# Four layers of a graph network on one core: the hops' matrix chunks fetched by GpSimd's indirect gathers in place of SyncE's transfers

**Trace summary.** One profiled execution on the slowest core, in us unless ns is written; L12 is line 12 of the kernel. 1 busy time (PEld: TensorE's weight loads), 2 busy tenths in 40 slices (PEclk: granted clock), 3 DMA queues, 4 the chain that ended last, 5 costly groups with the idle time before them and its releaser, 6 DMA issues.

```text
span 8127.5 us, 137608 instructions
## 1 busy us (share of the span) xinstructions
PE 5770.1 (71%) x42680; PEld 4290.0 (53%) x42681; DVE 4730.8 (58%) x10441; ACT 1533.6 (19%) x4319; POOL 4842.6 (60%) x5107
## 2 busy tenths in 40 slices
PE   3666777666757766676664877777767787777777
PEld 2566666666636666665664322222245555555555
DVE  5787888888848788888885000000045555555555
ACT  2111111111131111111110000000033333333333
POOL 0777777777627777777775111111047777777776
PEclk6656555666666565656665998999966666666666
DMA  5444444544544445444443999999923333332332
GB/s 192 77 81 83 83 81 80 84 81 82 88 152 83 82 81 83 83 79 83 81 81 106 407 426 403 426 403 426 427 71 81 81 81 82 82 81 81 81 82 69
DMA packets 795032, 1177.45 MB, mean 145 GB/s; under 512 B 617420, under 2 KB 645485, under 8 KB 766911
## 3 DMA queue, kind: packets, MB, share of 16 engines
q1 hardware_dynamic: 624379, 931.36, 37.4%
q0 software_dynamic: 164496, 230.86, 14.4%
q10 hardware_dynamic: 5684, 9.22, 0.4%
HBM read 919.30 MB, written 258.34 MB: 145 GB/s over the span
## 4 chain that ended last, share of the span: by engine, by line
POOL 40%; DMA 20%; issue 19%; PE 14%; DVE 5%; DVEq 1%; ACT 1%; ACTq 0%; POOLq 0%; SPq 0%
POOL arena L525 24%; POOL arena L557 15%; DMA arena<-B_d 13%; DMA arena<-tab,idx 5%; PE ps L949 5%; PE ps L1002 4%; PE ps L931 2%; DVE ps L1334 1%; DVE arena L1337 1%; DVE arena L1335 1%; PE ps L899 1%; PE ps L1029 1%; DMA tab<-arena 1%; DMA emb_d<-pair 1%; DVE pair L1298 0%
## 5 line engine op out<-in xcount | busy, mean ns | idle before, releaser
L525 POOL DMA_INDIRECT arena<-tab,idx x3232 | 3058.2, 946 | 1166.2 <-issue 1118.6
L557 POOL DMA_INDIRECT arena<-tab,idx x1664 | 1594.6, 958 | 646.0 <-issue 637.8
L949 PE MATMUL ps<-arena 128*128 x6656 | 1370.6, 392 | 852.1 <-DMA arena<-tab,idx 768.4
L949 PEld LDWEIGHTS ps<-arena 128*128 128x128 f32 x6656 | 1309.1, 301 | 925.7 <-issue 924.4
L931 PE MATMUL ps<-arena 128*64 128x98 f32 x15872 | 1346.6, 346 | 455.7 <-DVE arena L1337 448.5
L931 PEld LDWEIGHTS ps<-arena 128*64 128x64 f32 x15872 | 1138.3, 204 | 610.7 <-DVE arena L1337 552.1
L1002 PE MATMUL ps<-arena,ev 128*64 128x512 f32 (+1 forms) x4836 | 1106.2, 604 | 362.5 <-DMA arena<-B_d 274.5
L1002 PEld LDWEIGHTS ps<-arena,ev 128*64 128x64 f32 x4836 | 392.3, 143 | 1076.1 <-issue 738.1
L1335 DVE TENSOR_TENSOR arena<-arena,ps 128x784 f32<-128x784 f32 x992 | 957.3, 965 | 0.0
L1334 DVE TENSOR_TENSOR ps<-arena,ps 128x512 f32<-128x512 f32 x992 | 683.5, 689 | 431.2 <-PE ps L931 431.1
L548 POOL DMA_INDIRECT ev<-emb_d,dvI x186 | 175.9, 946 | 1271.0 <-PE ps L1002 1028.1
(11 more groups left out here) (241 smaller groups left out, 4120.2 us busy)
## 6 DMA issues: line engine op xcount, KB each, us to landing
arena<-B_d SPq DMA_DIRECT2D x186, 3136.0 KB, 24.8
B_d<-arena SPq DMA_DIRECT2D x248, 784.0 KB
arena<-tab,idx POOLq DMA_INDIRECT x4896
arena<-rel_d SPq DMA_DIRECT2D x208, 256.0 KB
tab<-arena SPq DMA_DIRECT2D x26, 1024.0 KB, 3.9
arena<-rec_d SPq DMA_DIRECT2D x63, 257.5 KB
attr_s<-arena SPq DMA_DIRECT2D x13, 512.0 KB, 3.1
arena<-attr_s SPq DMA_DIRECT2D x208, 32.0 KB
```

Source lines behind the costliest of these rows:

```text
L525: pool.indirect_dma_start(ring[:, at:at + D], None, table, bass.IndirectOffsetOnAxis(ap=idx[:, k % R, u:u + 1], axis=0)).then_inc(gather_o ...
L557: pool.indirect_dma_start(gat[:, r, k * 2 * D:(k + 1) * 2 * D], None, tab3, bass.IndirectOffsetOnAxis(ap=idx[:, r, k:k + 1], axis=0)).then ...
L949: ins = pe.matmul(ps[6 + r % 2][:, k * D:(k + 1) * D], S[:, r % 2, k, :], ring[:, bass.ds(at[k], D)], start=True, stop=True)
```

**Starting point.**

| What | Value |
|---|---|
| time, median of 3 runs | 8117.16 us (8117.09 to 8119.75) |
| the profiled execution | 8129.75 us, span 8127.5 us |
| TensorE matmuls, busy | 5770.1 us (71% of the span) |
| VectorE, busy | 4730.8 us (58%) |
| GpSimd, busy | 4842.6 us (60%) |
| the hops' matmuls, L1002 | 1106.2 us busy, 362.5 us idle before them, 274.5 of it released by chunks of `B_d` |
| one small gather of the hops, L548 on GpSimd | 946 ns, 186 of them |
| chunks of `B_d`, SyncE's queue | 186 of 3136.0 KB, 24.8 us from issue to landing (median) |

**Computes.**

```python
def _spmm(edge_vals, edge_index, x):
    dst, src = (edge_index[0], edge_index[1])
    msgs = edge_vals[:, None] * x[src]
    return jax.ops.segment_sum(msgs, dst, num_segments=x.shape[0])
emb = all_emb
acc = all_emb
for _ in range(n_layers):            # n_layers = 3
    emb = _spmm(edge_vals, edge_index, emb)
    acc = acc + emb
return acc / jnp.float32(n_layers + 1)
```

**Change tried.** SyncE brings only the first four chunks of the first hop. GpSimd fetches every other chunk by one indirect DMA of 128 rows of `B_d`, by a column of row numbers (`rowI`), and signals on `row_in`. The small gathers run four chunks ahead in place of eight and are issued by the same loop: at a hop's start four of them, then, after each chunk's matmuls, first the matrix gather of the chunk four further on and behind it that chunk's small gather.

```diff
+        rowI = sb("rowI", [P, NCH], I32)
...
+        row_in = [sem(f"row_in{u}") for u in range(BUFS)]
...
             sp.wait_ge(s_["l1_done"], 1)
-            for m in range(NH):
-                for c in range(NCH):
-                    u = m * NCH + c
-                    wait(sp, s_["hop_mm"], u - BUFS + 1)
-                    sp.dma_start(Bb[:, u % BUFS, :], B_d[c * P * COLS:(c + 1) * P * COLS].rearrange("(p x) -> p x", p=P)).then_inc(b_in[u % BUFS], 16)
+            for c in range(BUFS):
+                sp.dma_start(Bb[:, c, :], B_d[c * P * COLS:(c + 1) * P * COLS].rearrange("(p x) -> p x", p=P)).then_inc(b_in[c], 16)
...
+            rows_of_B = B_d.rearrange("(n x) -> n x", x=COLS)
+
+            def hop_rows(u):
+
+                pool.indirect_dma_start(ev[:, u % EVS, :], None, emb_d,
+                                        bass.IndirectOffsetOnAxis(ap=dvI[:, u % NCH:u % NCH + 1], axis=0)).then_inc(ev_in[u % EVS], 16)
+
             for m in range(NH):
                 pool.wait_ge(s_["emb_out"], 16 * (m + 1))
+                for c in range(BUFS):
+                    hop_rows(m * NCH + c)
                 for c in range(NCH):
                     u = m * NCH + c
-                    wait(pool, s_["hop_mm"], u - EVS + 1)
-                    pool.indirect_dma_start(ev[:, u % EVS, :], None, emb_d,
-                                            bass.IndirectOffsetOnAxis(ap=dvI[:, c:c + 1], axis=0)).then_inc(ev_in[u % EVS], 16)
+                    pool.wait_ge(s_["hop_mm"], u + 1)
+                    if u + BUFS < NH * NCH:
+                        n = (u + BUFS) % NCH
+                        pool.indirect_dma_start(Bb[:, u % BUFS, :], None, rows_of_B,
+                                                bass.IndirectOffsetOnAxis(ap=rowI[:, n:n + 1], axis=0),
+                                                bounds_check=NCH * P - 1, oob_is_err=False).then_inc(row_in[u % BUFS], 16)
+                    if c + BUFS < NCH:
+                        hop_rows(u + BUFS)
...
-                    pe.wait_ge(b_in[u % BUFS], (u // BUFS + 1) * 16)
+                    if u < BUFS:
+                        pe.wait_ge(b_in[u], 16)
+                    else:
+                        pe.wait_ge(row_in[u % BUFS], u // BUFS * 16)
...
+            dve.tensor_copy(rowI[:], stepV[:, 0:NCH])
```

**After the run.** The edit hardly moved the run time (+0.13%).

The changed kernel took 8128.91 us (median of 20 runs, 8120.99 to 8138.96) beside 8117.98 us for the kernel before (20 runs, 8110.57 to 8130.29): ratio 1.0013, 95% interval 1.0007 to 1.0019, which is 6 to 15 us slower. Whole executions scatter by 10 us either way, so single traces are compared by the length of one stretch that both have: from the first write of the embedding (`emb_d<-pair`) to the first operation of the layer norm behind the hops. Before it ran from 4456.76 to 5909.35 us, 1452.59 us; after, from 4450.44 to 5911.38 us, 1460.94 us. That is +8.35 us.

A forecast was written before the change was run, and what follows sets the result against it. The prediction took the DMA engines to bound the three hops, with the steady rate unchanged and about +5 us at the turns between hops: 8117 + 5 = 8122 us, range 8090 to 8190.

The forecast's parts named there:

- The steady pace: In the three hops, the rate of chunk transfers was taken as unchanged, since large rows leave little to a descriptor's cost.
- The issue is hidden by the chunks already waiting: In the hops, transfers wait about three chunks deep, 24.8 us from issue to landing, so one's slower start is hidden.
- The price of a hop's start: At turns between hops, small gathers behind prefetched chunks and an issue about 1 us longer: 1 to 3 us each, +5 together.
- The strongest way to a slower end: Software-queue rows in the hops carry a fixed cost, some 85 ns each: +125 us, about 8245 us; any slower end 0.32.

**Why the prediction was right.**

The prediction was that nothing much happens: 8122 us, most likely within 0.2%, because the bytes and the buffers stay and only the issuer changes. The kernel took 8128.91 us, 0.13% more than before. Of that, 8.35 us lie in the stretch of the three hops, the three passes over the matrix. The main cause is that GpSimd starts the first refill of each hop (the first chunk asked for once the hop's own matmuls have freed a buffer) later, at the one place where the DMA engines have nothing else to do: the first bytes came 2.81 us behind the second chunk's first matmul in place of 1.27 us, 1.54 us a hop and 4.6 us in all. With SyncE fetching only that first refill, three transfers of 182, it was 1.26 us again. The second cause is the small gathers, asked for later and in the queue of the large ones. They cost 1.09 us inside each hop, 3.3 us in all, and 1.5 us at the second of the two turns between hops. About 1 us was given back ahead of the first hop and in the first chunks' matmuls.

**The steady pace stays.** It was said that large rows leave little to the cost of a descriptor and that the engines' byte rate sets the pace. That held: four chunks took 30.4 us in both kernels, and the engines moved 426 GB/s before and 425 after. The Trainium skill, "DMA: Bandwidth & Descriptors", section "Bandwidth", lists 425 GB/s for a transfer of 16 MB issued from GpSimd; the trace agrees with its 425, for gathers of 3136 KB that follow one another without a gap.

**The issue is hidden by the chunks already waiting.** It was said that a slower start of one transfer doesn't show while three others wait. That held, and was shown by a delay: 3.1 us added before each of 182 gathers, 570 us in all, made the hops' stretch 9.6 us longer, once 3.2 us a hop. With only two buffers the cover is gone, and the kernel with GpSimd's gathers took 8602.4 us where SyncE's transfers took 8400.9.

**The price of a hop's start was mis-sized.** The sum was +5 us, from an issue about 1 us longer and small gathers that stand behind chunks fetched ahead, 1 to 3 us on each hop. The stretch of the hops grew by 8.35 us, inside the 3 to 9 us that these bounds add up to but above the 5 that was chosen. The issue's part was 1.54 us a hop, not 1: GpSimd's instruction began 0.79 us later than SyncE's, counted from the second chunk's first matmul (1.09 against 0.30 us), and from there the first bytes took 0.75 us longer (1.72 against 0.96 us). The Trainium skill, "DMA: Bandwidth & Descriptors", section "Latency and other measured facts", gives about 1 us to the first byte on GpSimd's path and about 0.6 us on SyncE's, 0.4 us apart; the trace, counted from the start of the issuing instruction, shows a wider gap, 0.75 us.

**A term was left out.** The small gathers were expected to cost only at the turns. They cost inside the hops: from the refill's first bytes to the last chunk a hop took 446.3 us in place of 445.2, and 445.2 again with the small gathers issued eight chunks ahead. Some 0.5 us of it falls on the last four chunks (30.4 us in place of 29.9); where the rest falls was not taken apart. With late small gathers but SyncE's chunks in a queue of their own it was 445.8 us, so about half goes with the late request and half with the shared queue. At the turns, where the whole of it was expected, 1.6 us were lost in two. That the forecast of +5 us came near 8.35 is thus in part luck: the place that it priced lost little, and one that it did not price lost 3.3 us.

**Why one turn lost time and the other did not.** From the last chunk's first matmul to the next hop's first the changed kernel took 33.8 us at both turns, since the small gather there waits for the chunks fetched ahead, as was predicted. The kernel before took 33.75 and 32.35 us. Its first turn was as long because the last chunk's 26 matmuls took 7.3 us there at a granted clock of 0.77, against 5.6 us at full clock in the next hop, so the result was ready 1.7 us later.

**The strongest way to a slower end was not there.** A fixed cost of 85 ns a row had been read from the early gathers of 5696-byte rows and would have given 125 us. Rows cut to 6272 bytes showed 6 ns a row at most: the stretch grew by 25.6 us for 24 more rows per engine and chunk, 182 times. That early stretch was slow for another reason; contention with its other transfers was named as one and was not tried.

**Still open.** With both the first refill by SyncE and the small gathers eight ahead, a hop up to its last chunk was still 0.75 us longer than before (454.83 against 454.08 us), though the refill by SyncE alone had given back 1.55 us a hop and the early small gathers alone 1.06. Why the two do not add was not tried.

**What to carry to other kernels.**

Where a queue of transfers is deep, as with the four buffers here, who issues them and how fast hardly matters; look for the places where the queue runs empty, and price a slower issuer there, once each. Something small that shares a queue with something large lands behind it (22.6 us from issue to landing here, 6.7 us in a queue of its own); look for the places where it is waited for. Before two stretches of a few microseconds are compared, see whether the same matmuls ran at the same granted clock in both: one chunk at a lower clock was worth 1.7 us, as much as the effects sought here. A consumer that walks the same data several times should turn round at the end: with the hops back and forth the kernel took 0.9957 of its time before, more than anything about the issuer was worth with four buffers.

**What the runs showed of the hardware that was not expected.**

- The write of 1664 KB of the embedding took 15.2 us with matrix chunks waiting in the engines' queues, about 11 us at the first hop's start, and 5.4 us when the second hop reused the chunks in the buffers and nothing else was in flight.
- With two buffers the matmuls themselves became slower: the granted clock in the middle of the first hop was 0.95 with four buffers, 0.86 with two and SyncE, 0.80 with two and GpSimd, with TensorE busy for 94.4, 87.7 and 79.9 of 120 us. The granted levels are 1.2 and 2.4 GHz, so these are mixtures; a chunk's 26 matmuls took 6.0, 6.7 and 7.1 us on average over the hops.
- 570 us of work added to GpSimd cost 10 us, and GpSimd's share of the page's busy time says nothing of either.
